# Reordering odd attention tiles, the opening and the last two expert blocks of an attention and mixture-of-experts kernel

**Profile.** One profiled execution on the slowest core, in us unless ns is written; L12 is line 12 of the kernel. 1 busy time (PEld: TensorE's weight loads), 2 busy tenths in 40 slices (PEclk: granted clock), 3 DMA queues, 4 the chain that ended last, 5 costly groups with the idle time before them and its releaser, 6 DMA issues. The chain is left out here.

```text
span 873.5 us, 22823 instructions
## 1 busy us (share of the span) xinstructions
PE 796.7 (91%) x8976; PEld 699.3 (80%) x8976; DVE 583.3 (67%) x1399; ACT 385.4 (44%) x892; POOL 358.2 (41%) x367
## 2 busy tenths in 40 slices
PE   5999999999999999999878899999999999999920
PEld 5888888887887878888757799989998999999920
DVE  2567878778787886878867455654565456547945
ACT  3444545445454444545324234543454344433335
POOL 3453174462836537174472743332333223232220
PEclk9999999999999999999999989999999999999965
DMA  9922122232312323121511274542335313427299
GB/s 307 349 76 74 51 83 68 96 104 74 103 49 78 97 89 111 49 83 46 200 49 39 85 174 99 147 98 50 86 75 146 77 19 96 118 24 212 26 269 331
DMA packets 86334, 96.23 MB, mean 110 GB/s; under 512 B 7038, under 2 KB 82084, under 8 KB 86256
## 3 DMA queue, kind: packets, MB, share of 16 engines
q1 hardware_dynamic: 70896, 77.74, 27.3%
q0 software_dynamic: 15360, 17.35, 10.7%
HBM read 51.91 MB, written 52.04 MB: 119 GB/s over the span
## 5 line engine op out<-in xcount | busy, mean ns | idle before, releaser
L565 POOL DMA_INDIRECT sums<-y,to x64 | 112.4, 1756 | 229.1 <-ACT y L713 204.0
L1060 DVE TENSOR_TENSOR s_sb<-bS,cmask 128x1024 f32<-128x1024 f32 x128 | 150.3, 1215 | 12.4 <-PE bS L838 11.0
L492 POOL DMA_INDIRECT slots<-x1g,idx_g x128 | 126.1, 985 | 52.2 <-issue 37.4
L705 ACT ACTIVATE hid<-bS 128x512 f32<-128x512 f32 x128 | 76.1, 598 | 100.0 <-PE bS L775 89.6
L773 PE MATMUL bS<-inT_hi,w_lo 128*128 128x512 f32 x256 | 101.6, 397 | 8.9 <-ACT hid L705 6.7
L775 PE MATMUL bS<-inT_hi,w_hi 128*128 128x512 f32 x256 | 101.2, 395 | 0.0
L774 PE MATMUL bS<-inT_lo,w_hi 128*128 128x512 f32 x256 | 101.1, 395 | 0.0
L1243 DVE TENSOR_TENSOR hid_lo<-hid,hid_hi 128x512 fp32r<-128x512 f32 x128 | 89.0, 696 | 4.4
L1223 DVE TENSOR_TENSOR w_lo<-w_raw,w_hi 128x512 fp32r<-128x512 f32 x52 | 34.6, 690 | 69.4 <-ACT w_hi L695 69.4
L1241 DVE CAST hid_hi<-hid 128x512 fp32r<-128x512 f32 x128 | 57.0, 445 | 35.5 <-ACT hid L705 34.3
L838 PE MATMUL bS<-q_exp,kT 32*128 32x256 f32 x1024 | 74.3, 405 | 3.6 <-ACT kT L612 2.9
(11 more groups left out here) (166 smaller groups left out, 2066.5 us busy)
## 6 DMA issues: line engine op xcount, KB each, us to landing
slots<-rows SPq DMA_DIRECT2D x16, 544.0 KB, 9.3
rows<-slots SPq DMA_DIRECT2D x16, 544.0 KB, 5.3
x_sb<-in_L_attn_X SPq DMA_DIRECT2D x16, 512.0 KB, 4.0
w_raw<-in_L_ffn_wi SPq DMA_DIRECT2D x8, 1024.0 KB, 6.8
w_raw<-in_L_ffn_wo SPq DMA_DIRECT2D x8, 1024.0 KB, 5.9
sums<-x1g SPq DMA_DIRECT2D x16, 512.0 KB, 3.5
xin<-in_L_attn_X SPq DMA_DIRECT2D x15, 512.0 KB, 5.0
x<-sums SPq DMA_DIRECT2D x5, 1024.0 KB, 7.0
```

Source lines behind the costliest of these rows:

```text
L492: pool.indirect_dma_start(slots, bass.IndirectOffsetOnAxis(ap=idx_g[:, j:j + 1], axis=0), x1g[:, half * TPS + t, :], None, bounds_check=la ...
L565: pool.indirect_dma_start(sums, bass.IndirectOffsetOnAxis(ap=to[k % 2][:, j:j + 1], axis=0), y[k % 2][:, j, :], None, compute_op=ALU.add). ...
L705: act.activation(hid[f % 2][:, :], bH[f % 2], ACT.Gelu_apprx_tanh).then_inc(gelu_done, 1)
L1060: dve.tensor_tensor(s_sb[r % 2][:, 2 * half:2 * half + 2, :, :, :].rearrange("p i h j q -> p (i h j) q"), bS[half][:, :, :].rearrange("p i ...
```

**Timings so far.**

| what | before |
|---|---|
| time, median of 3 (lowest, highest) | 877.26 us (874.51, 878.57) |
| profiled execution: its time, its span | 875.24 us, 873.5 us |
| TensorE (PE) busy over the span | 796.7 us (91%) |
| VectorE, ScalarE, GpSimd busy | 583.3, 385.4, 358.2 us |
| 0 to 10 us: TensorE busy, granted clock | 2.94 us, 1.00 |
| 10 to 20 us: TensorE busy, granted clock | 7.76 us, 0.94 |
| 20 to 30 us: TensorE busy, granted clock | 9.41 us, 0.89 |
| 200 to 300 us (attention): TensorE, VectorE busy | 96.81, 78.97 us |
| 700 to 780 us (experts): TensorE busy | 80.00 us |
| 830 to 840 us: TensorE busy, DMA | 5.31 us, 176 GB/s |
| 840 to 850, 850 to 860, 860 to 873.5 us: TensorE busy | 0, 0, 0 |
| the same three stretches, DMA | 353, 370, 305 GB/s |

**Reference program.**

```python
# X: 16 sequences x 512 tokens x 256, 16 heads of 16
Q, K, V = X @ Wq, X @ Wk, X @ Wv              # reshaped to (B, L, H, d)
W = cumsum(einsum('blhd,blhe->blhde', K, V), axis=1)
Y = einsum('blhd,blhde->blhe', Q, W).reshape(B, L, D)
x = layernorm(X + Y @ Wo)
# 8 groups of 1024 tokens, 8 experts, top 2, capacity 128 per group and expert
probs = softmax(x @ w_router)
mask = one_hot(top_k(probs, 2)); priority = cumsum(mask) * mask - 1
expert_in = x of the chosen tokens             # (group, expert, 128, 256)
h = gelu(expert_in @ wi[e])                    # 256 -> 1024
out = sum over experts of probs * (h @ wo[e])  # 1024 -> 256
x = layernorm(x + out)
```

**Patch.** Odd tiles project the values before the keys, turn the keys only behind the output projection, and the routing counts move behind the values product of the tile. The opening starts on TensorE with products of a constant tile (7, and 3 more later), turns the first tile when the identity is there, and takes queries, keys and values in this order; Wq is loaded by ScalarE's queue. Blocks 14 and 15 become four sub-blocks of two groups each: groups 4 and 5 with experts 6 and 7, then groups 6 and 7 with experts 6 and 7. In them GpSimd casts the hidden high part, and the statistics and norms of finished groups are interleaved on VectorE and ScalarE.

```diff
 # SyncE, after the loads of the sums of groups 0 to 3
         load_sums(4)
         store(0)
         load_sums(5)
         store(1)
+        store(2)
         load_sums(6)
         load_sums(7)
-        for g in range(2, G):
+        for g in range(3, G):
             store(g)
...
 # TensorE, opening
-        pe.wait_ge(c_done, POOL_CONSTS)
+        def warm(count):
+            for _ in range(count):
+                pe.matmul(bS[1][:, 1, 0:P], average[:, :], average[:, :], start=True, stop=True)
+
+        pe.wait_ge(average_done, 1)
+        warm(WARM[0])
+        pe.wait_ge(ident_done, 1)
         turn_x(0)
+        warm(WARM[1])
+        pe.wait_ge(wlo_done, 1)
+        pe.wait_ge(xlo, 1)
+        queries(0)
...
+        pe.wait_ge(wlo_done, 2)
+        new_keys(0)
...
+        turn_keys(0)
...
+        scores(0)
         pe.wait_ge(wlo_done, 4)
+        new_values(0)
...
 # TensorE, slot(n)
-                if n % TPG == TPS + 1 and n > TPG:
-                    pe.wait_ge(cum_read, n // TPG)
-                new_keys(n + 2)
-                new_values(n + 2)
                 if n % 2 == 0:
+                    new_keys(n + 2)
+                    new_values(n + 2)
                     queries(n + 2)
-            if n + 2 < TILES:
-                turn_keys(n + 2)
+                    turn_keys(n + 2)
+                else:
+                    new_values(n + 2)
+                    if n % TPG == TPS + 1 and n > TPG:
+                        pe.wait_ge(cum_read, n // TPG)
+                    new_keys(n + 2)
                 pe.wait_ge(v_done, n + 3)
...
                 project(n - 1)
-            if n % TPG == TPS and n > TPG:
-                pe.wait_ge(kt_done, n + 3)
-                places(n // TPG - 1)
+            if n % 2 == 1 and n + 2 < TILES:
+                turn_keys(n + 2)
...
                 values(n)
+            if n % TPG == TPS and n > TPG:
+                pe.wait_ge(kt_done, n + 3)
+                places(n // TPG - 1)
             if n + 2 < TILES:
                 scores(n + 2)
...
 # ScalarE, attention tiles
-                        k_out(n + 2, (t + 2) % TPS)
+                        if t % 2 == 0:
+                            k_out(n + 2, (t + 2) % TPS)
                         v_out(n + 2, p if t < 2 else 1 - p, (t + 2) % TPS)
+                        if t % 2 == 1:
+                            k_out(n + 2, (t + 2) % TPS)
...
 # TensorE, blocks 14 and 15 (SUBS = 4, SUB_G = 2, SUB_N = 14)
-        expert_block(BLOCKS - 2, 2, E - 2, E)
-        expert_block(BLOCKS - 1, 3, E - 1, None)
+        def hidden_sub(q, f):
+            if f == 0:
+                pe.wait_ge(in_lo, KD * (SUB_N + q + 1))
+            cols = slice(f * P, (f + 1) * P)
+            pe.wait_ge(gelu_done, FT * (SUB_N + q) + f + 1)
+            for h in range(KD):
+                ins = three(bH[f % 2][:, 0:SUB_G * P], w1_hi[q % 2][:, h, cols], w1_lo[q % 2][:, h, cols],
+                            inT_hi[:, h, sub_cols(q)], inT_lo[:, h, sub_cols(q)], h == 0, h == KD - 1)
+            ins.then_inc(hid_ps, 1)
...
+        for q in range(SUBS):
+            for f in range(FT):
+                hidden_sub(q, f)
+            if q < SUBS - 1:
+                turn_sub(q + 1)
+            for j in range(SUB_G):
+                outputs_sub(q, j)
...
 # GpSimd, sub-blocks
+        def cast_hidden(q, f):
+            pool.wait_ge(gelu_done, FT * (SUB_N + q) + f + 3)
+            pool.tensor_copy(hid_hi[:, f, sub_cols(q)], hid_part(f)).then_inc(hid_hi_done, 1)
...
 # VectorE, one sub-block of four
+        for f in range(FT):
+            low_hidden(0, f)
+            statistics(0, (f,), ln2)
+        rows_lo_sub(1)
+        slot_tokens(15, 3, E - 1, E)
+        statistics(1, range(TPG), ln2)
+        second_variance(0, ln2)
```

More of the change, by code:

```diff
@@ L41 @@
 HALF_G = G // 2
-ACT_NORMS = (2, 3, 4, 5, 6)
+ACT_LAST = 3
 EMPTY_DMAS = SLOTS // (BLK_G * CAP) + 1
@@ L238, in layer @@
     parity_done, tri_done = m.sem("parity_done"), m.sem("tri_done")
+    ident_done, average_done = m.sem("ident_done"), m.sem("average_done")
     whi_done, wlo_done = m.sem("whi_done"), m.sem("wlo_done")
@@ L277, in layer @@
     RT_STEPS = 22
-    POOL_CONSTS = 8
+    POOL_CONSTS = 7
+    WARM = (7, 3)
     LAST = SEQS - 1
@@ L319, in groups, with sub_cols, sub_row, sub_group @@
         body(G - 1)
+    SUBS, SUB_G, SUB_N = 4, 2, BLOCKS - 2
+    def sub_cols(q):
+        return slice(q % 2 * SUB_G * P, (q % 2 + 1) * SUB_G * P)
+    def sub_row(q, j):
+        return SUB_G * (q // 2) + j
+    def sub_group(q, j):
+        return HALF_G + sub_row(q, j)
+    def hid_part(f):
+        return hid[f % 2][:, f // 2 % 2 * SUB_G * P:(f // 2 % 2 + 1) * SUB_G * P]
     block = m.block()
@@ L326, in _ @@
         sp.dma_start(xin[0][:, 0:2, :], x_rows[0][:, 0:2, :]).then_inc(x0_ld, 16)
-        for n, w in enumerate((Wq, Wk, Wv)):
-            sp.dma_start(w_raw[n][:, :, :], w.rearrange("(k p) n -> p k n", p=P)).then_inc(w_ld[n], 16)
+        sp.dma_start(w_raw[1][:, :, :], Wk.rearrange("(k p) n -> p k n", p=P)).then_inc(w_ld[1], 16)
         sp.dma_start(wr[:, :, :], w_router.rearrange("(k p) e -> p k e", p=P)).then_inc(wr_ld, 16)
         sp.dma_start(wo[:, :, 0:D], Wo.rearrange("(k p) n -> p k n", p=P)).then_inc(wo_ld, 16)
+        sp.dma_start(w_raw[2][:, :, :], Wv.rearrange("(k p) n -> p k n", p=P)).then_inc(w_ld[2], 16)
         sp.dma_start(xin[0][:, 2:TPS, :], x_rows[0][:, 2:TPS, :]).then_inc(xin_ld[0], 16)
@@ L450, in _ @@
         step.step(pool.memset(hmask[:, :, :], 1.0))
-        step.step(pool.memset(rows[0][:, :, :], 0.0))
         step.wait()
         pool.affine_select(out=ident[:, :], in_=ident[:, :], compare_op=ALU.not_equal, fill=1.0, base=0,
-                           pattern=[[-1, P]], channel_multiplier=1).then_inc(c_done, 1)
-        pool.iota(rows[0][:, :, TOKEN], [[0, BLK_G]], TOKENS, 1, allow_small_or_imprecise_dtypes=True).then_inc(z_done, 1)
+                           pattern=[[-1, P]], channel_multiplier=1).then_inc(ident_done, 1)
         step.step(pool.affine_select(out=hmask[:, :, :], in_=hmask[:, :, :], compare_op=ALU.is_ge, fill=0.0, base=0,
@@ L472, in _ @@
         pool.memset(kv_none[:, :, :], 0.0).then_inc(c_done, 1)
+        step.step(pool.memset(rows[0][:, :, :], 0.0))
+        for v in v_pad:
+            pool.memset(v[:, :, :, :], 0.0).then_inc(v_zero, 1)
+        step.wait()
+        pool.iota(rows[0][:, :, TOKEN], [[0, BLK_G]], TOKENS, 1, allow_small_or_imprecise_dtypes=True).then_inc(z_done, 1)
         pool.memset(x1g[:, :, D:ROW], 0.0).then_inc(x1g_zero, 1)
@@ L577, in _, with add_sub, add_13 @@
             add_rows(4 * pair + 4, 0, 2 * pair + 2)
-        for n, k, e in ((13, 1, E - 1), (14, 2, E - 2), (15, 3, E - 1)):
-            add_rows(n, k, e)
+        def cast_hidden(q, f):
+            pool.wait_ge(gelu_done, FT * (SUB_N + q) + f + 3)
+            pool.tensor_copy(hid_hi[:, f, sub_cols(q)], hid_part(f)).then_inc(hid_hi_done, 1)
+        def add_sub(q, j):
+            g = sub_group(q, j)
+            pool.wait_ge(y_done, BLK_G * SUB_N + SUB_G * q + j + 3)
+            pool.sem_inc(pool_past, 1)
+            pool.indirect_dma_start(sums, bass.IndirectOffsetOnAxis(ap=to[q % 2][:, sub_row(q, j):sub_row(q, j) + 1], axis=0),
+                                    y[q % 2][:, sub_row(q, j), :], None, compute_op=ALU.add).then_inc(added[g], 16)
+        def add_13(g):
+            pool.wait_ge(y_done, BLK_G * 13 + g + 3)
+            pool.sem_inc(pool_past, 1)
+            pool.indirect_dma_start(sums, bass.IndirectOffsetOnAxis(ap=to[1][:, g:g + 1], axis=0),
+                                    y[1][:, g, :], None, compute_op=ALU.add).then_inc(added[g], 16)
+        for g in range(HALF_G - 1):
+            add_13(g)
+        for f in range(FT):
+            cast_hidden(0, f)
+        add_13(HALF_G - 1)
+        for g in range(HALF_G):
+            pool.wait_ge(added[g], 16 * E)
+            pool.sem_inc(added_seen, 1)
+        add_sub(0, 0)
+        for q in range(1, SUBS):
+            for f in range(FT):
+                cast_hidden(q, f)
+            if q == 2:
+                pool.wait_ge(added[sub_group(1, 1)], 16 * (E - 1))
+            add_sub(q - 1, 1)
+            if q % 2 == 1:
+                pool.wait_ge(added[sub_group(q, 0)], 16 * (E - 1))
+            add_sub(q, 0)
+        pool.wait_ge(added[G - 1], 16 * (E - 1))
+        add_sub(3, 1)
     @block.scalar
@@ L644, in _ @@
         act.activation(wv_hi[:, :, 0:D], w_raw[2][:, :, :], ACT.Copy).then_inc(whi_done, 1)
+        act.wait_ge(parity_done, 1)
+        q_out(0, 0)
+        k_out(0, 0)
         act.wait_ge(wr_c_done, 1)
         act.activation(wv_hi[:, :, D:D + E], wr_c[:, :, :], ACT.Copy).then_inc(whi_done, 1)
-        act.wait_ge(parity_done, 2)
         act.wait_ge(woT_ps, 1)
-        act.activation(woT[:, :, :, :].rearrange("p a b c -> p (a b c)"), bS[0][:, 1, :], ACT.Copy).then_inc(woT_done, 1)
```

(197 more changed lines are left out.)

30 lines of the change are left out of this document (12 added, 18 removed).

**Estimate beforehand.** The prediction took TensorE to bound the kernel nearly everywhere, with the end bound by transfers and the norm chain. It summed 877.3 - 5 (opening) - 7 (attention) - 6 (end) = 859 us, between 851 and 868.

**Outcome.** Run time went down by 3.0%.

The changed kernel takes 850.14 us (median of 4 runs, 848.83 to 851.66) against 876.43 us (874.51 to 878.57): a ratio of 0.970, 95% interval 0.967 to 0.973, or 26.3 us less. The forecast was 859 us, between 851 and 868. The profiled execution took 848.83 us, with a span of 847.0 us.

What follows compares the result with a forecast made beforehand.

Steps and rivals of the forecast that it cites:

- The direction: Whole kernel: expected faster, with a chance of 0.93, against 0.04 within half a per cent and 0.03 slower.
- the term for the end: End of the kernel: fewer stores and loads left there, still bound by transfers and the norm chain; 6 us gained.
- the term for the attention tiles: Attention stage: later counts and values first in odd tiles save TensorE waits; 7 us net of 13.
- that copy long done: Attention: behind the values product, the kT copy would have ended well before the counts, saving 6 waits, 7.0 us together.
- the discount: Attention: only 7 us of the 13 taken, since VectorE waits later in each group for the counts.
- The reason given: Odd attention tiles: with values first, ScalarE copies them under the keys product; some 0.2 us per tile, 6 us at best.
- The opening: 5 us forecast: Opening: TensorE needs only the identity to begin, queries come first, copies overlap, warm-up may lift the half clock; 5 us.
- TensorE's own work is the same: End: four half-wide blocks were to cost TensorE no more work of its own than before.
- The way to a slower kernel: Experts and attention: late half-wide hidden steps while VectorE's later counts eat the attention gain; about 882 us, slower at 0.03.
- The first half of it: End: half-wide hidden steps, passing ScalarE, GpSimd and VectorE with statistics between, run 0.3 us late each over 32 steps.
- The second half: Attention: VectorE's later counts eat the gain of that stage, taken as 7 us.

**Why the prediction was wrong.**

The forecast was 859 us (851 to 868), as 5 us from the opening, 7 from the attention tiles and 6 from the end. The kernel took 850.14 us, 26.3 us less than before and just under the range. The direction and the term for the end stood; the term for the attention tiles was half of what came, and the opening gave 1.8 us more than its term.

**Main cause: time that TensorE lost to ScalarE's copies in attention.** With the counts put back in front of the values product the kernel took 856.65 us, with the odd tiles put back 856.51 us, and with both 862.71 us: 6.5, 6.4 and 12.6 us more than 850.14 us. Half of the measured gain is here, and the two halves of it simply add. A group of eight tiles went from 52.42 to 50.27 us, which is one wait of the count product for ScalarE's copy of kT, the turned keys (7.0 us in six groups before), and some 0.25 us in each of four odd tiles. The forecast had that copy long done by the time of the counts. It is not: in all seven groups the counts still start 0.06 us behind its end, so the new place just covers the wait and has no slack to spare, and a group got back 1.10 us of the 1.2.

**The step that failed: the discount.** The rows gave 7 us for the counts and 6 us for the odd tiles, and the prediction then took only 7 of these 13, because VectorE would get the counts later and might give some back. The attention tiles behind the opening gave 14.4 us in the trace; with both steps undone they took 14.6 us more in the trace, and the whole kernel 12.6 us more. VectorE paid nothing: in the tile looked at it reads the counts within 0.1 us of the end of their product, and ends the low part that the projection needs 0.7 us before TensorE gets there. TensorE had 0.7 us left idle in 100 us of attention afterwards, where it had 3.1. One scores product, the turning of x and two projections stand between the counts and that use, 3.2 us in the changed kernel, against 2.4 us of VectorE's work; their lengths could have been read from the trace of before. The discount is not the whole miss: with all 13 us taken, the sum is 877.3 - 5 - 13 - 6 = 853 us, still 3 us too slow. Of these, 1.8 us are the opening and 0.8 us the time before itself, which is 876.4 us with the fourth run. The forecast counted 32 odd tiles where 31 have the new order, which changes little.

**The odd tile.** The reason given, values first so that ScalarE copies them under the keys product, was only half of it. With values first and the keys turned at once, the kernel took 859.39 us, 2.9 us more than with the old order, and TensorE waited 0.47 us for the keys copy in 24 odd tiles. The gain needs the turning moved behind the projection, which then stands over that copy. The distances between starts of matmuls, read in the odd tiles from 70 to 370 us of each trace, show what the list of waits does not:

| odd tile, start to start, us | before | changed | values first, keys turned at once |
|---|---|---|---|
| last product on x to what follows it | 0.29 | 0.35 | 0.75 |
| turning of keys to what follows it | 0.37 | 0.20 | 0.03 |
| projection to what follows it | 0.21 | 0.12 | 0.21 |
| sum | 0.87 | 0.67 | 0.99 |

The changed kernel is not free of it: its projection still starts 0.05 us behind the copy of x_sb, eight columns that come out of the values product, as it did before, and 0.35 us behind the start of the last keys product, where a product otherwise follows in 0.12 us. So by an estimate 0.2 us are left in each odd tile.

**The opening: 5 us forecast, 6.8 us by tile 8.** The first scores started at 12.41 instead of 18.89 us. The warm-up products are a small part: without them tiles 0 and 8 came 1.3 us later and tile 63 1.1 us later, and the whole kernel took 850.87 us, no measurable difference. In that kernel the queries' matmuls were some 0.21 us apart, the pace of 1.2 GHz, and 0.12 us with the warm-up, that of 2.4 GHz; the granted clock of the first 10 us reads 1.00 in both, so the lower level is read from the distances. The Trainium skill, in "TensorE: Matmul & The Clock Gate", section "Wait — 56ns, not 53.3ns?", gives N / 1.2 GHz from start to start at the lower level, by which I estimate 213 ns for 256 columns, and the trace agrees with some 214 ns. It gives N / 2.4 GHz plus about 2.5 ns at the upper one, by which I estimate 109 ns; here the trace shows about 118 ns, and that decides.

The clock had a part of its own behind the first tile. In the kernel before, TensorE stood idle for 2.1 us ahead of the first scores, the granted clock was 0.50 from 20 to 22 us, and these scores took 2.09 us; in the changed kernel it was 1.00 from 10 to 30 us and they took 1.15. The new opening does not always escape a fall: of six kernels with it and its warm-up, three, those with the end put back, with the odd tiles put back and with the keys turned at once, show a granted clock of 0.83 from 10 to 20 us in their profiled executions. They mask tile 8 at 65.2 to 65.5 us, the three others at 63.3 to 63.7, so a reading of the opening from one trace can be off by some 2 us.

The rest comes with the new order, the first turning of x at 4.28 instead of 6.22 us and queries first; no kernel undid that order alone, so its share is read from the traces.

**The end: 6 us forecast, 6.1 us by the traces, 5.3 us by the kernel with only the end put back (855.44 us).** The sum was right by luck, as two errors cancel; "TensorE's own work is the same" was not right. From the end of block 13 to the last matmul the four sub-blocks take 47.9 us where two full blocks take 45.3, and what follows the last matmul is 29.5 us instead of 38.2. So 8.7 us were gained from transfers and the norm chain, and 2.6 us paid on TensorE. Of the 8.7, the last adding DMA gave 2.9 us (7.1 to 4.24), the last load 3.3 (11.53 to 8.22) and what follows the start of the last statistics 2.3 (18.0 to 15.7). The forecast took a DMA that ended at 842.4 us for the last adding one; the last ended at 843.70 us.

**The way to a slower kernel** was half-wide hidden steps that are late, with the attention gain eaten up. The first half of it has the right sign, at 2.6 us instead of 10, and not all of that is lateness: the list of waits shows 0.4 us for TensorE there, and by an estimate from their distances, 192 products of 256 columns at 0.120 us take 0.9 us more than 96 of 512 columns at 0.230. The second half did not happen. By the forecast's own terms the two would have given 859 + 10 + 7 = 876 us and not the 882 that it named.

**What stays open.** Between the last attention tile and the end of block 2, 1.2 us of the gain were lost (102.0 against 100.8 us), and of the six other kernels one shows 102.4 us there and five 100.4 to 101.0, which follows none of the edits. VectorE waits 6.4 to 7.4 us there for GpSimd's report of finished additions, but it does so in the kernel before and in all others too, so that wait does not tell them apart. What does was not tried. Also, the parts undone by a kernel (12.6 + 5.3 us) leave 8.4 of 26.3 us for the opening, 1.6 more than its trace shows; 1.1 of this is that passage, which the kernel with both steps undone ran in 100.9 us. In the four sub-blocks of the end the other kernels that have them take 47.8 to 49.7 us, against 47.9. No kernel parted the sub-blocks from the order of stores and norms.

**What to carry to other kernels.**

On an engine that is busy 97% of a stage, list its remaining waits and multiply by their count: here the wait that was covered by work of the same engine came back nearly in full, as 6.5 us for 7.0 us of listed waits. Then read the distances between its starts as well, since the other 6.4 us stood in no list of waits and were for the most part counted as busy time. Before a part of such a sum is discounted for another engine's later input, compare the work between the new place and its first use with what that engine has to do in between. When a product is moved to cover a copy, look at the next copy in line as well, since it may end up uncovered.

**What was not expected of the hardware.**

The same 1 MB load of sums took 8.22 us in the changed kernel and 11.53 us before, and the last adding DMA 4.24 us against 7.1 us, though each moves the same bytes; with the end put back they took 11.60 and 7.39 us. What differs is the traffic beside them. Before, the first store was issued at 833.03 us, 2.3 us ahead of the last matmul, and in the changed kernel at 802.05 us, 15 us ahead of it. So before, two stores and three loads of 1 MB overlapped the last adding DMA, and two loads and three stores the last load; in the changed kernel it was one store and one load, and one load and three stores. The DMA engines moved 353 and 370 GB/s from 840 to 860 us before, and 246 and 333 GB/s from 820 to 840 us in the changed kernel. That the traffic is the reason is argued from this and not shown: no run changed it alone.
